# Query slots in another order, a bias carried over the turn, and one VectorE maximum over two PSUM banks

## The chip, the cores and the metric

The kernel is one program on one core of a Trainium2 chip. The metric is the device time of one execution in microseconds. Times before and after are medians over runs.

## What is computed

Two images of 64 x 64 pixels with 64 channels go through a dynamic 3 x 3 convolution, get 77 text tokens behind them (4173 tokens of 64 features, padded to 33 tiles of 128), then a phase memory layer, then a mixture of attention experts with a small feed-forward part. The change lies in the attention of that last layer, cut here to what matters:

```python
sx = jnp.einsum('bsh,ndh->bnsd', x, hl_w) + hl_b[None, :, None, :]
q = jnp.einsum('bnsd,neod->bneso', sx, wq)      # 4 experts per head share k and v
k = jnp.einsum('bnsd,nod->bnso', sx, wk)
v = jnp.einsum('bnsd,nod->bnso', sx, wv)
scores = jnp.einsum('bnesd,bntd->bnest', q, k) * d ** 0.5 + causal
att = jax.nn.softmax(scores, axis=-1)
qkv = jnp.einsum('bnest,bntd->bnesd', att, v)
```

There are 2 x 4 = 8 heads of 16 features, each with 4 experts, and a causal mask. The softmax needs the maximum of each row of scores.

## The kernel before

One *turn* is one head; there are eight. A *row* is a tile of 128 queries with all four experts (33 rows, 0 to 32), and rows are grouped into nine *quads* (`quad_rows`: quad 0 is row 0, quad k is rows 4k - 3 to 4k), taken in ascending or descending order by turns.

For each row the scores are computed twice. First for the maxima: `maxima` (L1331) multiplies the row's queries of one expert with up to 512 keys into one of four PSUM buffers `ps_max`; such a buffer is an *item*, its matmuls are a *chunk*. VectorE reduces each item to a column of `pmax` (`reduce_item`, L1241), and after a row's last item all columns to `nmax` (`reduce_row`, L1249). POOL splits the maximum into three bf16 terms (`split_row`, L1154 to L1160), PE transposes them into a ring bank (`bias_products`, L1344), and ScalarE copies them as three more rows into the queries (`take_bias`, L1187). This is the row's *bias*.

Then the scores proper: one matmul per block of 128 keys and 512 (4 experts x 128) queries (L1381) into one of four ring banks `ps_ring`, from which ScalarE takes the exponential into `prob` (L1203). Four blocks of four rows make a *group*; its value products (L1401, two passes per block) sum into another ring bank, held while the quad is open. At a quad's end ScalarE copies the sums (L1215), PE transposes them (L1409) and VectorE divides (L1275, L1284); that is a fold. Scores use the lower 64 rows of PE's array, maxima the upper 64, so the two run beside each other.

The maxima run ahead of the scores: in a turn the maxima of 17 later rows of its own head (row 13 and rows 17 to 32, `CURRENT`) and then of 16 early rows of the next head (rows 0 to 12 and 16 to 14, `NEXT`) are taken. The last two groups of a turn's value products are carried into the next turn (`PREVIOUS`). The biases are not: the last row's bias is taken in the turn in which its maximum is taken.

Class `Plan` (from L838) sets the order. It simulates the engines at build time with fixed costs and picks, step by step, what PE starts next: a score, a chunk, a bias, a fold or value products ("av"). The lists that come out are followed by each engine word for word in `follow`. A turn begins only when the list of the one before is done. The first maxima, ahead of turn 0, have a list of their own (`opening`), and so has the last turn (`closing`), which takes maxima of 17 rows alone.

The queries lie in SBUF in five slots and one for quad 0 (`slot_of`). A slot shared by two quads is loaded again by SP once the scores of the quad in it are done (`quad_before`, `load_queries`, 6 DMAs each). SP's queue takes these waits in a fixed order, in SP's `follow`.

Of the kernel before, what the change touches and what calls it, by code (L numbers as in the profile page):

```python
# [10 lines left out]
P = 128  # L11
# [35 lines left out]
def build(nc, x, txt, packed, out):  # L47
# [13 lines left out]
    with top:  # L61
# [641 lines left out]
        with ExitStack() as st:  # L703
# [15 lines left out]
            slot_of = lambda k: (QSLOTS, 0, 1, 2, 3, 4, 0, 1, 4)[k]  # L719
# [31 lines left out]
            ps_max = [pb(st, f"ps_max{k}", [P, BANK]) for k in range(BUFFERS)]  # L751
# [86 lines left out]
            class Plan:  # L838
# [10 lines left out]
                def __init__(self, rows, with_weights, shift=0, leaves=False):  # L849
# [4 lines left out]
                    self.n_items, self.shift = len(items), shift  # L854
                    chunks = [(n, row, k, item, c) for n, (row, k, item) in enumerate(items) for c in range(len(item.chunks))]
                    self.bank_of, self.use_before = {("sums", QUADS - 1, PREVIOUS): 0}, {}
                    jobs, folds = [], []
# [9 lines left out]
                    whole = False  # L867
# [52 lines left out]
                    def bias_from():  # L920
                        if n_bias >= len(rows) or rows[n_bias] not in split_at:
                            return never
                        return max(split_at[rows[n_bias]], free_at[bank()])
# [6 lines left out]
                    while True:  # L930
# [25 lines left out]
                        elif kind == "chunk":  # L956
# [6 lines left out]
                            if c == len(item.chunks) - 1:  # L963
                                vector = max(vector, lower + self.THROUGH) + 62 + 1.048 * item.columns
                                read_at[n] = vector + self.SIGNAL
                                self.steps.append(("max", row[0], k, row[1]))
                                if n_chunk == len(chunks) or chunks[n_chunk][1] != row:
                                    vector += self.ROWMAX
                                    self.steps.append(("rowmax", row[0], 0, row[1]))
                                    split_at[row] = vector + self.SPLIT  # L970
                        else:
                            now = max(base + (0 if whole else self.SWITCH), start)
                            whole = True
                            if kind == "bias":
                                row = rows[n_bias]
# [7 lines left out]
                            elif kind == "fold":  # L983
# [3 lines left out]
                                upper = lower = now + self.FOLD  # L987
                                vector = max(vector, upper + self.THROUGH) + self.SUM
# [19 lines left out]

            opening = Plan([(i, NEXT) for i in early_rows], False)
# [5 lines left out]
            class Turn:  # L1015
# [12 lines left out]
                def row_slot(self, n):  # L1028
                    return (n + self.odd) % 2
# [22 lines left out]
            with nc.Block() as block:  # L1052
                @block.sync
                def _(sp):
# [43 lines left out]
                    def follow(t):  # L1098
# [649 lines left out]
```

## Time and profile before

| | us |
|---|---|
| median of 3 runs | 3775.11 (3759.51, 3775.11, 3800.28) |
| the profiled execution, its own time | 3751.82 |
| its span in the profile | 3750.0 |
| mean granted TensorE clock, share of the full one | 0.923 |

The profile is one execution; its 1.8 us beside the span are start and end. PE is TensorE's matmuls, PEld its weight loads, DVE is VectorE, ACT ScalarE, POOL GpSimd, SPq SyncE's DMA issues. Durations of matmuls include the pipeline, so two that overlap count twice what PE's array gives. "[0.33 <-PE x L1]" behind a row is idle time of the engine ahead of it and what ended it. The attention stage runs from about 390 to 3512 us.

### The profile page before, as it was taken

How to read it: one execution, taken by the hardware profiler on the slowest of the kernel's cores; microseconds unless marked ns; L12 is line 12 of the kernel's file. 1: busy time of each engine (PE TensorE's matmuls, PEld its weight loads, DVE VectorE, ACT ScalarE, POOL GpSimd, SP SyncE). 2: the span in 40 equal slices, each digit the busy share in tenths (PEclk: the TensorE clock that was granted, in tenths of full speed). 3: DMA queues.
4: the chain of work that ended last, by engine and by line, in shares of the span. 5: the costliest groups of instructions: out<-in, count | busy, mean ns of one | idle time of the engine just before them, and what ended most of it. 6: DMA issues, size and time to landing. Idle time of an engine off the chain costs nothing. (4 is left out here: it accounts for less than half of the span.)

```text
span 3750.0 us, 62779 instructions
## 1 busy us (share of the span) xinstructions
PE 3293.4 (88%) x23239; PEld 1172.4 (31%) x23239; DVE 3203.6 (85%) x5508; ACT 2681.3 (72%) x5083; POOL 289.1 (8%) x1130
## 2 busy tenths in 40 slices
PE   5596799999999999989999999899999999999713
PEld 1273233233323332323333333233333233332303
DVE  7447789988998899889988998899899988994396
ACT  3404068887888788878887888788878887888611
POOL 5100100010001000100010001000100010000000
PEclk8768589999999999999999999999999999999955
DMA  1103100001000000000000000100000000000001
GB/s 63 28 1 106 58 17 10 5 5 30 10 6 5 27 12 5 6 27 9 10 6 26 10 10 5 27 10 10 5 26 10 10 6 22 1 6 1 1 0 23
DMA packets 52408, 61.09 MB, mean 16 GB/s; under 512 B 20693, under 2 KB 47317, under 8 KB 50261
## 3 DMA queue, kind: packets, MB, share of 16 engines
q1 hardware_dynamic: 52085, 56.90, 5.3%
q8 instruction: 189, 3.10, 0.3%
q14 instruction: 134, 1.10, 0.1%
HBM read 40.46 MB, written 16.40 MB: 15 GB/s over the span
## 5 line engine op out<-in xcount | busy, mean ns | idle before, releaser
L1241 DVE TENSOR_REDUCE pmax<-ps_max 128x1 f32<-128x512 f32 (+2 forms) x4488 | 2725.5, 681 | 227.7 <-PE ps_max L1331 201.0
L1203 ACT ACTIVATE prob<-ps_ring 128x512 f32<-128x512 f32 x4488 | 2312.5, 606 | 367.2 <-PE ps_ring L1381 313.2
L1381 PE MATMUL ps_ring<-query,keys 51*128 51x512 f16 x4480 | 1440.1, 384 | 49.4 <-ACT prob L1203 28.0
L1401 PE MATMUL ps_ring<-prob,vhead 128*32 128x512 f32 x8976 | 1217.3, 618 | 18.0 <-issue 9.3
L1331 PE MATMUL ps_max<-keys,query 48*128 48x512 f16 (+2 forms) x4128 | 1012.3, 344 | 44.7 <-DVE pmax L1241 12.3
L1381 PEld LDWEIGHTS ps_ring<-query,keys 51*128 51x128 f16 x4480 | 343.1, 93 | 1068.8 <-ACT prob L1203 861.3
L1331 PEld LDWEIGHTS ps_max<-keys,query 48*128 48x128 f16 x4128 | 300.3, 94 | 332.5 <-DVE pmax L1241 272.2
L1331 PE MATMUL ps_max<-ahead,query 48*128 48x512 f16 (+2 forms) x1760 | 366.6, 320 | 23.3 <-DVE pmax L1241 14.5
L1401 PEld LDWEIGHTS ps_ring<-prob,vhead 128*32 128x32 f32 x8976 | 192.9, 109 | 326.8 <-issue 272.6
L1154 POOL CAST mpart<-nmax 128x4 bf16<-128x4 f32 x264 | 53.3, 202 | 2702.1 <-DVE nmax L1249 2702.1
L1187 ACT ACTIVATE query<-ps_ring 3x512 f16<-3x512 f32 x256 | 150.5, 588 | 139.7 <-PE ps_ring L1344 138.3
L1331 PEld LDWEIGHTS ps_max<-ahead,query 48*128 48x128 f16 x1760 | 128.2, 97 | 167.2 <-DVE pmax L1241 138.2
L1344 PEld LDWEIGHTS ps_ring<-identb,mpart 128*32 128x32 bf16 x1056 | 76.3, 99 | 169.5 <-issue 97.3
L1344 PE MATMUL ps_ring<-identb,mpart 128*32 128x128 bf16 x1056 | 106.5, 227 | 24.3 <-POOL mpart L1160 24.2
L1215 ACT ACTIVATE osum<-ps_ring 128x512 f32<-128x512 f32 (+1 forms) x72 | 42.9, 596 | 100.0 <-PE ps_ring L1401 98.9
L1275 DVE RECIPROCAL rden<-ps_ring 128x16 f32<-128x16 f32 (+1 forms) x72 | 17.6, 244 | 96.6 <-PE ps_ring L1409 96.3
L1589 PE MATMUL ps<-con,mix 128*128 128x128 f32 x33 | 8.3, 428 | 88.4 <-DVE mix L1517 88.4
L1336 PE MATMUL ps_max<-mask_r,mask_a 64*128 64x256 bf16 x264 | 74.0, 280 | 0.0
L1383 PE MATMUL ps_ring<-mask_r,mask_a 64*128 64x256 bf16 x264 | 73.2, 277 | 0.0
L1337 PE MATMUL ps_max<-mask_r,mask_b 64*128 64x256 bf16 x264 | 72.9, 276 | 0.0
L1384 PE MATMUL ps_ring<-mask_r,mask_b 64*128 64x256 bf16 x264 | 72.3, 274 | 0.0
L116 ACT ACTIVATE attn<-attn 128x1536 f32<-128x1536 f32 (+1 forms) x6 | 8.0, 1371 | 89.9 <-DVE attn L104 89.9
(199 smaller groups left out, 1675.4 us busy)
## 6 DMA issues: line engine op xcount, KB each, us to landing
query<-queries_scratch SPq DMA_DIRECT2D x384, 64.0 KB, 2.5
queries_scratch<-part SPq DMA_DIRECT2D x4, 2112.0 KB, 6.6
keys<-keys_scratch SPq DMA_DIRECT2D x16, 192.0 KB
keys_scratch<-part SPq DMA_DIRECT2D x1, 2112.0 KB, 6.7
con<-packed_dram SPq DMA_DIRECT2D x1, 2068.0 KB, 9.7
x_sb<-x_dram SPq DMA_DIRECT2D x2, 1024.0 KB, 8.6
tokens_scratch<-acc SPq DMA_DIRECT2D x8, 256.0 KB, 2.0
out_dram<-mix SPq DMA_DIRECT2D x2, 1024.0 KB
```

Source lines behind the costliest of these rows:

```text
L1154: nc.gpsimd.tensor_copy(diag[0], nmax[:, slot, :]).then_inc(s.split, 1)
L1187: nc.scalar.activation(queries_of(i)[BIAS:BIAS + 3], ps_ring[plan.bank_of[step]][BIAS:BIAS + 3, :].rearrange("p (e s) -> p e s", e=NE), AC ...
L1203: nc.scalar.activation(prob[:, n % NP, :], ps_ring[plan.bank_of[step]][:, :], ACT.Exp, scale=float(HD) ** 0.5 / PRODUCT).then_inc(now.exp_ ...
L1241: nc.vector.tensor_reduce(dst, src, AX.X, ALU.max).then_inc(s.max_read, 1)
L1331: last = nc.tensor.matmul(ps_max[buffer][:, col0:col0 + w], queries_of(i)[UP:UP + TERMS3, e], source[UP:UP + TERMS3, key0:key0 + w], start ...
L1336: nc.tensor.matmul(o[:, :, 64:P], mask_a[UP:P, :], mask_r[UP:P, :, :], start=False, stop=False)
L1337: last = nc.tensor.matmul(o[:, :, 0:64], mask_b[UP:P, :], mask_r[UP:P, :, :], start=False, stop=True)
L1344: last = nc.tensor.matmul(bank[BIAS:BIAS + 32, e * P:(e + 1) * P], mpart[:, slot, e * 32:(e + 1) * 32], identb[:, :], start=True, stop=True)
L1381: last = nc.tensor.matmul(o, keys[0:KM, j * P:(j + 1) * P], queries_of(i)[0:KM], start=True, stop=(j < i))
L1383: nc.tensor.matmul(o[:, :, 0:64], mask_a[0:UP, :], mask_r[0:UP, :, :], start=False, stop=False)
L1384: last = nc.tensor.matmul(o[:, :, 64:P], mask_b[0:UP, :], mask_r[0:UP, :, :], start=False, stop=True)
L1401: last = nc.tensor.matmul(ps_ring[plan.bank_of[("sums", quad_of(ii), at)]][32 * q:32 * q + 32, :], vhead[:, jj, :], prob[:, nblock[(ii, jj ...
```

## The change

1. Quad 7's queries go into slot 2, which quad 3 uses, and no longer into slot 1, which quad 2 uses. SP's waits and loads are put in the order that follows from it.
2. The bias of the last early row (row 14) of the next head is taken in the next turn, at least 3.1 us into the planner's count, and no longer at the end of its own. PE, ScalarE and the slot numbers of the maximum follow.
3. The four buffers of maxima become one tensor of four banks. Where the planner finds two items of 512 columns of experts e and e + 1 (same keys, same row) in buffers b and b + 1, both full when VectorE could start on the first, one `tensor_reduce` over both banks takes two columns of `pmax`, waits for both and frees both.

```diff
-            slot_of = lambda k: (QSLOTS, 0, 1, 2, 3, 4, 0, 1, 4)[k]
+            slot_of = lambda k: (QSLOTS, 0, 1, 2, 3, 4, 0, 2, 4)[k]
...
-            ps_max = [pb(st, f"ps_max{k}", [P, BANK]) for k in range(BUFFERS)]
+            ps_maxima = pb(st, "ps_maxima", [P, BUFFERS * BANK])
+            ps_max = [ps_maxima[:, k * BANK:(k + 1) * BANK] for k in range(BUFFERS)]
...
                     if with_weights:
                         jobs = [(len(groups) - CARRY + c, PREVIOUS) for c in range(CARRY)]
                         jobs += [(g, CURRENT) for g in range(len(groups) - (CARRY if leaves else 0))]
+                        biases = [(early_rows[-1], PREVIOUS)] + (rows[:-1] if leaves else rows)
+                        split_at[biases[0]] = 3100.0
...
                             if c == len(item.chunks) - 1:
-                                vector = max(vector, lower + self.THROUGH) + 62 + 1.048 * item.columns
+                                ready = lower + self.THROUGH
+                                if self.steps and newest == (row, k - 1) and ready <= newest_start and self.joins(row, k - 1):
+                                    self.joined.add(newest)
+                                    vector += 1.048 * item.columns
+                                    read_at[n - 1] = vector + self.SIGNAL
+                                    newest = None
+                                else:
+                                    newest, newest_start = (row, k), max(vector, ready)
+                                    vector = newest_start + 62 + 1.048 * item.columns
+                                    self.steps.append(("max", row[0], k, row[1]))
                                 read_at[n] = vector + self.SIGNAL
-                                self.steps.append(("max", row[0], k, row[1]))
...
+                def joins(self, row, k):
+
+                    return k % 2 == 0 and k + 1 < row[0] // 4 * NE and (self.max_number[(row, k)] + self.shift) % BUFFERS < BUFFERS - 1
+
...
-                        for quad in range(QSLOTS + 1, QUADS - 1):
-                            sp.wait_ge(qk_mm, quad_end[quad_before(quad, False)])
-                            load_queries(t.head, quad)
+                        sp.wait_ge(qk_mm, quad_end[quad_before(6, False)])
+                        load_queries(t.head, 6)
                         if leaves:
-                            sp.wait_ge(qk_mm, quad_end[quad_before(3, True)])
-                            load_queries(next_head, 3)
+                            sp.wait_ge(qk_mm, quad_end[quad_before(2, True)])
+                            load_queries(next_head, 2)
+                        sp.wait_ge(qk_mm, quad_end[quad_before(7, False)])
+                        load_queries(t.head, 7)
+                        if leaves:
                             clear(t)
                             sp.wait_ge(qk_mm, quad_end[quad_before(4, True)])
                             load_queries(next_head, 4)
-                        sp.wait_ge(qk_mm, quad_end[quad_before(QUADS - 1, False)])
-                        load_queries(t.head, QUADS - 1)
+                        sp.wait_ge(qk_mm, quad_end[quad_before(8, False)])
+                        load_queries(t.head, 8)
                         if leaves:
-                            for quad in (1, 2):
+                            for quad in (1, 3):
                                 sp.wait_ge(qk_mm, quad_end[quad_before(quad, True)])
                                 load_queries(next_head, quad)
...
+                    def reduce_two(n, buffer, slot, item, s):
+                        dve.wait_ge(s.max_mm, n + 2)
+                        e0, u0 = item.places[0][0:2]
+                        nc.vector.tensor_reduce(pmax[:, slot, e0:e0 + 2, u0],
+                                                ps_maxima[:, buffer * BANK:(buffer + 2) * BANK].rearrange("p (a c) -> p a c", a=2),
+                                                AX.X, ALU.max).then_inc(s.max_read, 2)
```

## Rows read from the trace of the kernel before

**Rows 1.** The page: busy time, share of the span and instructions by engine

```profile
PE 3293.4 (88%) x23239; PEld 1172.4 (31%) x23239; DVE 3203.6 (85%) x5508; ACT 2681.3 (72%) x5083; POOL 289.1 (8%) x1130
```

**Rows 2.** Tile qfirst, first score of each turn: duration ns min/median/max, first and last start

```profile
L1381 PE MATMUL ps_ring<-qfirst,keys x8: 580/604/606, 484.2 to 3146.6; 51*128 51x512 f16 x8
```

**Rows 3.** Waits in one turn, 856 to 1240 us: us in total, times, longest

```profile
PEld ps_max L1331 <- DVE pmax L1241: 47.6, 121, 0.7
...
DVE pmax L1241 <- PE ps_max L1331: 24.6, 12, 11.1
```

**Rows 4.** Timeline in long rows: start us, us, engine line op [idle before <-releaser]

```profile
1499.87 17.42 DVE L1241 TENSOR_REDUCE pmax<-ps_max 128x1 f32<-128x512 f32 x29
...
1505.47 2.06 ACT L1203 ACTIVATE prob<-ps_ring 128x512 f32<-128x512 f32 x4 [0.32 <-PE ps_ring L1381]
...
1505.98 0.09 PEld L1331 LDWEIGHTS ps_max<-keys,query 48*128 48x128 f16 x1 [0.50 <-DVE pmax L1241]
1506.12 0.09 PEld L1381 LDWEIGHTS ps_ring<-query,keys 51*128 51x128 f16 x1
...
1506.44 1.07 PE L1401 MATMUL ps_ring<-prob,vhead 128*32 128x512 f32 x8
...
1507.86 2.06 ACT L1203 ACTIVATE prob<-ps_ring 128x512 f32<-128x512 f32 x4 [0.33 <-PE ps_ring L1381]
```

**Rows 5.** Timeline in the closing turn, behind its last maximum: nothing on VectorE

```profile
3446.36 2.06 ACT L1203 ACTIVATE prob<-ps_ring 128x512 f32<-128x512 f32 x4 [0.32 <-PE ps_ring L1381]
...
3448.75 2.06 ACT L1203 ACTIVATE prob<-ps_ring 128x512 f32<-128x512 f32 x4 [0.33 <-PE ps_ring L1381]
```

**Rows 6.** Exponentials behind quad 8's maxima, two turns: ACT busy (count), clock, DMA, GB/s

```profile
1138.44:1237.00 98.56, 73.82 (x144) 0.98 0.04 11
3420.00:3508.70 88.70, 74.03 (x144) 1.00 0.00 1
```

**Rows 7.** Timeline around the largest idle time of VectorE in a turn

```profile
1149.47 0.17 DVE L1249 TENSOR_REDUCE nmax<-pmax 128x4 f32<-128x8 f32 x1
...
1154.45 3.94 SPq L1070 DMA_DIRECT2D query<-queries_scratch  x6
...
1155.24 4.12 PE L1401 MATMUL ps_ring<-prob,vhead 128*32 128x512 f32 x24 [0.62 <-ACT prob L1203]
...
1160.78 2.48 DVE L1241 TENSOR_REDUCE pmax<-ps_max 128x1 f32<-128x512 f32 x4 [11.14 <-PE ps_max L1331]
```

**Rows 8.** Timeline at the end of a turn and the start of the next

```profile
1236.69 0.27 PE L1384 MATMUL ps_ring<-mask_r,mask_b 64*128 64x256 bf16 x1
...
1240.02 0.59 PE L1344 MATMUL ps_ring<-identb,mpart 128*32 128x128 bf16 x4 [3.06 <-POOL mpart L1160]
...
1240.34 1.98 PE L1401 MATMUL ps_ring<-prob,vhead 128*32 128x512 f32 x8
...
1242.25 0.60 PE L1381 MATMUL ps_ring<-qfirst,keys 51*128 51x512 f16 x1
...
1243.42 1.89 DVE L1241 TENSOR_REDUCE pmax<-ps_max 128x1 f32<-128x512 f32 x3 [4.65 <-PE ps_max L1331]
```

**Rows 9.** Opening and turn's end: busy (count) PE PEld DVE ACT POOL, clock, DMA, GB/s

```profile
391.00:482.00 91.00, 84.46 (x312) 29.94 (x310) 86.48 (x155) 8.82 (x15) 12.59 (x62) 0.50 0.11 30
1236.00:1243.40 7.40, 4.34 (x32) 1.71 (x30) 2.73 (x6) 2.31 (x6) 0.82 (x4) 0.77 0.12 30
```

**Rows 10.** Groups by form: VectorE reading PSUM, and one long reduction from SBUF

```profile
L1241 DVE TENSOR_REDUCE pmax<-ps_max 128x1 f32<-128x512 f32 x3840 | 2332.0, 681 | 199.1 <-PE ps_max L1331 196.2
...
L1241 DVE TENSOR_REDUCE pmax<-ps_max 128x4 f32<-128x512 f32 x392 | 257.6, 682 | 26.6 <-PE ps_max L1337 22.6 <-PE ps_max L1331 3.2
...
L1505 DVE TENSOR_REDUCE mix<-prodg 128x528 f32<-128x2112 f32 x8 | 29.5, 3684 | 0.3
...
L385 DVE TENSOR_TENSOR state<-state,ps 64x64 f32<-64x64 f32 x64 | 13.9, 217 | 3.2 <-PE ps L461 2.2
...
L364 DVE TENSOR_TENSOR att<-ps,con 128x512 f32<-128x512 f32 x16 | 10.2, 681 | 2.9 <-PE ps L448 2.9
```

More of the change, by code:

```diff
@@ L853, in __init__ @@
                     self.max_number = {(row, k): n for n, (row, k, _) in enumerate(items)}
-                    self.n_items, self.shift = len(items), shift
+                    self.n_items, self.shift, self.joined = len(items), shift, set()
                     chunks = [(n, row, k, item, c) for n, (row, k, item) in enumerate(items) for c in range(len(item.chunks))]
                     self.bank_of, self.use_before = {("sums", QUADS - 1, PREVIOUS): 0}, {}
-                    jobs, folds = [], []
+                    jobs, folds, biases = [], [], rows
                     free_at, held, before = [0.0] * RING, [False] * RING, [None] * RING
@@ L866, in __init__ @@
                         held[0], before[0] = True, ("sums", QUADS - 1, PREVIOUS)
-                    whole = False
+                    whole, newest, newest_start = False, None, 0.0
                     n_score = n_chunk = n_job = n_bias = n_fold = 0
@@ L920, in bias_from @@
                     def bias_from():
-                        if n_bias >= len(rows) or rows[n_bias] not in split_at:
+                        if n_bias >= len(biases) or biases[n_bias] not in split_at:
                             return never
-                        return max(split_at[rows[n_bias]], free_at[bank()])
+                        return max(split_at[biases[n_bias]], free_at[bank()])
                     def fold_from():
@@ L974, in __init__ @@
                             if kind == "bias":
-                                row = rows[n_bias]
+                                row = biases[n_bias]
                                 step = (kind, row[0], 0, row[1])
@@ L987, in __init__ @@
                                 upper = lower = now + self.FOLD
+                                newest = None
                                 vector = max(vector, upper + self.THROUGH) + self.SUM
@@ L1026, in signals_of, with row_number, row_slot @@
                     return self.then if at == PREVIOUS else self.now
-                def row_slot(self, n):
-                    return (n + self.odd) % 2
+                def row_number(self, i, at):
+                    return self.before.order[(i, NEXT)] if at == PREVIOUS else self.plan.order[(i, at)]
+                def row_slot(self, n, at=0):
+                    return (n + self.odd + (1 if at == PREVIOUS else 0)) % 2
                 def item_buffer(self, n):
@@ L1183, in _, with take_bias @@
                 def _(act):
-                    def take_bias(plan, step, s):
-                        kind, i, j, at = step
-                        act.wait_ge(s.bias_mm, plan.order[(i, at)] + 1)
+                    def take_bias(n, i, bank, s):
+                        act.wait_ge(s.bias_mm, n + 1)
                         nc.scalar.activation(queries_of(i)[BIAS:BIAS + 3],
-                                             ps_ring[plan.bank_of[step]][BIAS:BIAS + 3, :].rearrange("p (e s) -> p e s", e=NE),
+                                             ps_ring[bank][BIAS:BIAS + 3, :].rearrange("p (e s) -> p e s", e=NE),
                                              ACT.Copy).then_inc(s.bias_in, 1)
@@ L1205, in follow @@
                             elif kind == "bias":
-                                take_bias(plan, step, now)
+                                take_bias(t.row_number(i, at), i, plan.bank_of[step], t.signals_of(at))
                             elif kind == "read":
@@ L1221, in _ @@
                         if step[0] == "bias":
-                            take_bias(opening, step, signals[1])
+                            take_bias(opening.order[(step[1], NEXT)], step[1], opening.bank_of[step], signals[1])
                     all_turns(act, follow)
@@ L1258, in follow @@
                                 n = plan.max_number[((i, at), j)]
-                                reduce_item(n, t.item_buffer(n), t.row_slot(plan.order[(i, at)]), max_items(i)[0][j], now)
+                                reduce = reduce_two if ((i, at), j) in plan.joined else reduce_item
+                                reduce(n, t.item_buffer(n), t.row_slot(plan.order[(i, at)]), max_items(i)[0][j], now)
                             elif kind == "rowmax":
@@ L1305, in wait_for_use @@
                         elif use[0] == "bias":
-                            pe.wait_ge(s.bias_in, plan.order[(use[1], use[3])] + 1)
+                            pe.wait_ge(s.bias_in, plan.order[(use[1], NEXT if use[3] == PREVIOUS else use[3])] + 1)
                         elif use[0] == "sums":
@@ L1372, in follow @@
                             elif kind == "bias":
-                                n = plan.order[(i, at)]
-                                bias_products(n, t.row_slot(n), bank, now)
+                                n = t.row_number(i, at)
+                                bias_products(n, t.row_slot(n, at), bank, t.signals_of(at))
                             elif kind == "score":
```

4 lines of the change are left out of this document (3 added, 1 removed).

## The prediction, made before the changed kernel ran

> **What bounds the kernel now.** I read the page's busy times first, then the waits of one turn, a timeline of the long rows, the end of the last turn, and the two places where VectorE stands idle longest. A change of 1% (38 us) is about what a measurement of this kernel can tell from none.
>
> The page makes PE and VectorE look alike: 88% and 85% of the span [rows 1]. PE's share is made of overlapping, modelled matmul ends, so it says little. The attention stage is eight turns; the first scores of turns 0 and 7 lie (3146.6 - 484.2) = 2662.4 us apart, so a turn takes 380.3 us [rows 2]. That is where the change acts.
>
> In the long rows VectorE looks like the bound: 29 maxima in one piece without a gap, (17.42 - 0.08) / 29 = 0.598 us each (0.681 us of work, of which 0.083 overlaps the next), 2.39 us for the four of a group, and PE waits for a buffer 121 times a turn, 47.6 us [rows 3, 4]. But a second loop has the same length. ScalarE starts the four exponentials of a group at 1505.47 and the next four at 1507.86: 2.39 us for 2.06 us of work, then 0.33 idle. Its parts: the fourth score starts 0.65 us after the first exponential (1506.12), when that one's bank comes free; 0.32 later, at 1506.44, the value products start and keep PE about 0.99; the next score is ready for ScalarE 0.43 behind them, at 1507.86. That is 0.65 + 0.32 + 0.99 + 0.43 = 2.39 [rows 4]. The wait for VectorE at 1505.98 is over 0.14 us before the wait for the bank ends. So VectorE has no say in that loop.
>
> The closing turn proves it. Behind its last maximum VectorE does nothing, and the groups still start 2.39 us apart (3446.36, 3448.75), with the same 0.33 idle [rows 5]. The same 144 exponentials took 98.56 us in a middle turn, with maxima and 15 of the 16 bias steps of the next head's rows in between, and 88.70 us in the closing turn, with neither; the difference, 9.86 us, is 0.66 per bias step [rows 6]. The maxima cost the scores nothing. I take the loop of scores, exponentials, ring banks and value products as the bound of a turn, and VectorE as a close second.
>
> **Slot order of the queries.** Per turn this moves two loads of 6 DMAs. Before, quad 2 of the next head waits until quad 7's scores are done; VectorE finishes row 4 at 1149.64 and gets its next maximum at 1160.78: 11.14 us idle of 24.6 per turn, of which 3.94 is the issue of six DMAs [rows 3, 7]. After, quad 2 may be loaded early (slot 1 is its own), and the same load delay falls on quad 3, behind 30 more items (rows 8 to 5), 30 x 0.598 = 18 us of maxima; so that wait shrinks to nothing, or to a few us if the scores are no faster. The price: quad 7's maxima now need the end of quad 3's scores, about 25 groups or 60 us into a turn, while VectorE reaches them after 186 items, 111 us: 50 us of cover. SP's later waits (next head's quad 4, quad 8, clearing) have tens of us too. But the 11.14 are VectorE's, not the scores'. During them PE goes on scoring; what it loses is clock: 24 value products (three groups) take 4.12 us there and a group at full rate 1.0, so 1.1 us [rows 7, 4]. I count half of that per turn, 0.5 x 7 = 4 us (bounds 0 and 8), since other changes of quad may do the same without a stall. If VectorE decided, it would be 11.14 x 7 = 78 us.
>
> **Carried bias.** Seven turn ends (between the eight turns; the opening keeps its wait). PE ends the last score's mask by about 1236.9, waits 3.06 us for the last row's maximum and POOL's split, does the bias at 1240.02, then two value groups of which the first takes 1.98 us at a fallen clock (granted 0.77 on average of this stretch, the full level being 1.0, 2.4 GHz), and the next turn's first score starts at 1242.25 [rows 8, 9]. After, the value products start at about 1236.9, take 1.0 us, and the score starts at 1237.9: 4.35 us earlier. The bias step isn't gone; it costs 0.66 later in the turn. Net 3.7 us, x 7 = 26 us. Bounds: the wait alone less nothing (3.06 x 7 = 21 us), and the whole 4.65 us of idle time of VectorE plus the clock's 0.9 (39 us) [rows 8]. What is late next? The next keys and quad 5's queries are issued by SP only behind the last score, so they don't move; quad 5 is wanted after the 14 items of row 13, at least 14 x 0.598 = 8.4 us in, and its loads are the last of 14 DMAs of about 0.66 us each (six in 3.94), 9.2 us, and have then to land, 2.5 us by the page: some 3 us too late at worst, 20 us in all. Since three value groups and the carried bias share PE with row 13, I take 0.
>
> **Pairs of maxima.** A pair must start at buffer 0, 1 or 2. A turn has 480 full-width items, 240 pairs of experts. In a row whose first item falls on an even buffer all fit, in the others every second: going through the rows by hand, 177 or 183 a turn, with opening and closing 1440 of 1920. The planner also asks that both be full when the first could start. The trace has no 1024-wide maximum. From two PSUM operations of VectorE, 64 columns in 217 ns and 512 in 681, a column takes 1.036 ns and 512 more 0.530 us; a pair then costs 0.598 + 0.530, 0.07 less than two [rows 10, 4]. Bounds: no saving at all, and the whole fixed part of one instruction, 0.681 - 512 x 0.001036 = 0.15. A far bound on the other side is the reduction that takes 3684 ns for 2112 columns, 1.74 ns each, 0.29 lost per pair; but that one has 528 outputs, and four outputs against one cost nothing here (682 and 681 ns), so I leave it out of the sum [rows 10]. At most 1440 x 0.07 = 101 us of VectorE's work go. The Trainium skill, "Vector Engine (DVE) Microarchitecture Reference", section 5.2, gives about 75 ns of fixed cost per instruction; by that it would be an estimated 108 us, the same picture.
>
> On the path almost none of it counts: the loop of ScalarE stays 2.39 us when VectorE needs 2.25 (both pairs of four) to 2.32 (one). Only ahead of the first turn, where no scores run, does VectorE set the pace (86.48 busy of 91 us) [rows 9]: 39 possible pairs x 0.07 = 2.7, I take 2 us.
>
> Against it: two buffers come free together, later for the first. PE then has two chunks of 0.22 us to place, and where the second lands between the fourth score and the value products, the group is 0.22 longer. In the steady pattern they fit beside other scores or into the idle time of about 0.4 us ahead of the fourth score [rows 4]. I take 0; bounds minus 10 (smoother) and plus 75 us.
>
> **Sum.** 26 + 4 + 2 = 32 us. The profiled execution took 3751.8 us; it would be 3720. The median of the runs shown is 3775.1, 0.6% longer; I take the same 32 off it: **3743 us**, 0.8% faster. Its own range is 3715 to 3765.
>
> **Rivals.**
> *VectorE decides after all.* For it: its gapless maxima, 47.6 us of waits for its buffers and the 11.14 us stall [rows 3, 4, 7]. Then 78 + 4.65 x 7 = 33 + 101 = 212 us go: 3563 us. Against it: rows 5 and 6. A part of it is likelier: the planner's list is made anew, and if pairs let it fill a fifth of ScalarE's 0.33 us in half of the 1120 groups, 37 us more go: 3706 us. The Trainium skill, "VectorE: DVE Perf Modes", section "Rules for kernel authors", tells to minimise the count of operations; it speaks for this rival, and the trace agrees on the overhead (0.07 us) but not on who waits for it.
> *Pairs slow PE (the other side).* PE works strictly in the list's order. Chunks that slip in ahead of the value products cost 0.22 us each; the gain of 32 us is gone from 145 of 1120 groups on (13%), and at 35% (392 groups, 86 us) the time is 3775 - 32 + 86 = 3829 us. For it: later, lumped releases, and PE's waits for buffers in nearly each group already [rows 3]. Against: the planner times the chunks itself.
> *Few pairs are taken.* If VectorE has slack, the second is seldom full when the first starts. Then VectorE stays at 0.598 each and the time is the forecast's, 3745 us.
>
> **How the numbers follow.** Forecast 0.50, few pairs 0.06 (same time), VectorE decides in full 0.08, in part 0.20, pairs slow PE 0.16. Faster by over 1% (below 3737): a quarter of the first two, 0.14, and 0.28, together 0.42. Slower by over 1%: most of the slow case, 0.12. The rest, 0.46, lies within 1%. The range leaves out the full first rival and the worst of the slow one: 3665 to 3795 us.
>
> **What the changed profile would show.** Right: turns of about 376 us; the first score of a turn within 2 us of the last one before it, no 3 us wait for POOL there; VectorE not idle for quad 7's end behind row 4; its busy time down by the pairs taken, its idle time up by as much; and groups in long rows still 2.39 us apart with 0.3 us of ScalarE idle. Wrong: groups closer than 2.35 us (VectorE had been the bound), or many longer than 2.5 (pairs in PE's way), or a new wait behind row 13 or at quad 3.

## The result, and the profile after

| | before | after |
|---|---|---|
| median of the runs compared | 3758.5 us (20 runs, 3725.8 to 3800.3) | 3720.2 us (20 runs, 3692.1 to 3765.3) |
| ratio, 95% interval | 1 | 0.9901 (0.9876 to 0.9927) |
| span of the profiled execution | 3750.0 | 3711.4 |
| mean granted clock | 0.923 | 0.930 |

The kernel became 1.0% faster. The ratio leaves out executions more than 1.5% above the fastest of the same kernel (one of the 20 after), so it isn't exactly that of the medians. The forecast of 3743 us stood on the three runs shown then (median 3775.1). In this comparison the kernel before has a median 16.6 us lower; of the 22.8 us between forecast and result, 16.6 are that and 6.2 are the change, which took off 38.3 instead of 32.

Where the 38.6 us of the two spans went: first the first scores of the turns, in the kernel after.

```profile
L1411 PE MATMUL ps_ring<-qfirst,keys x8: 386/387/603, 493.7 to 3107.4; 51*128 51x512 f16 x8
```

A turn takes (3107.4 - 493.7) / 7 = 373.4 us against 380.3 [rows 2]: 7 x 6.95 = 48.7 us less. Against it stand 3.4 us more in the opening (first maximum's matmul to first score, 97.4 against 94.0), 6.1 us by which the opening began later (396.3 against 390.2 us; the code ahead of it is the same, and in the profiled executions with this code it began anywhere from 363.7 to 397.0 us, so a part of any difference between two spans is this alone), and 0.6 us in the closing turn: 48.7 - 10.1 = 38.6. So the change itself is worth 44.7 us in this pair of profiles.

The page after: busy times by engine.

```profile
PE 3294.1 (89%) x23239; PEld 1168.5 (31%) x23239; DVE 3164.7 (85%) x4741; ACT 2684.0 (72%) x5083; POOL 289.2 (8%) x1130
```

VectorE has 5508 - 4741 = 767 instructions and 38.9 us less to do, and its share stays 85% [rows 1]: the median of one reduction by form says what became of the pairs.

```profile
L1269 DVE TENSOR_REDUCE pmax<-ps_maxima 128x1 f32<-128x512 f32 x2306 | 1445.4, 681 | 107.0 <-PE ps_maxima L1361 104.3
L1253 DVE TENSOR_REDUCE pmax<-ps_maxima 128x2 f32<-128x1024 f32 x767 | 923.2, 1217 | 62.7 <-PE ps_maxima L1361 61.6
```

767 pairs were taken of 1440 that fit: 39 in the opening, 94 in each turn, 70 in the closing one. A pair takes 1217 ns, 536 more than one item (681). Spread over all pairs, 38.9 us are 0.051 us of busy time each.

The end of the same turn as in rows 8, after (start us, us, engine line op):

```profile
1234.38 0.27 PE L1414 MATMUL ps_ring<-mask_r,mask_b 64*128 64x256 bf16 x1
...
1234.58 1.07 PE L1431 MATMUL ps_ring<-prob,vhead 128*32 128x512 f32 x8
...
1235.58 0.39 PE L1411 MATMUL ps_ring<-qfirst,keys 51*128 51x512 f16 x1
...
1236.33 1.89 DVE L1269 TENSOR_REDUCE pmax<-ps_maxima 128x1 f32<-128x512 f32 x3 [8.24 <-PE ps_maxima L1361]
```

From the last score's mask to the next turn's first score it is 1.20 us (1235.58 - 1234.38), against 1242.25 - 1236.69 = 5.56 [rows 8]. I call this the gap. The wait for POOL is gone, and the group at a fallen clock takes 1.07 instead of 1.98. VectorE now stands idle 8.24 us here: its last maximum ended at 1228.09, 6.3 us *ahead of* the last score's mask. Before, it ended 2.1 us behind it (1243.42 - 4.65 = 1238.77).

VectorE behind row 4, after, where it stood idle for 11.14 us [rows 7]:

```profile
1153.54 0.17 DVE L1277 TENSOR_REDUCE nmax<-pmax 128x4 f32<-128x12 f32 x1
1153.63 2.35 DVE L1253 TENSOR_REDUCE pmax<-ps_maxima 128x2 f32<-128x1024 f32 x2
1158.32 2.48 DVE L1269 TENSOR_REDUCE pmax<-ps_maxima 128x2 f32<-128x512 f32 x4 [2.34 <-PE ps_maxima L1361]
```

The stall is gone; 2.34 us is the longest one there. VectorE's idle time went to the turn's end, where PE no longer waits for it. The long rows, after:

```profile
1439.41 2.06 ACT L1224 ACTIVATE prob<-ps_ring 128x512 f32<-128x512 f32 x4 [0.33 <-PE ps_ring L1411]
1439.92 0.09 PEld L1361 LDWEIGHTS ps_maxima<-keys,query 48*128 48x128 f16 x1 [0.51 <-DVE pmax L1269]
...
1441.80 2.06 ACT L1224 ACTIVATE prob<-ps_ring 128x512 f32<-128x512 f32 x4 [0.33 <-PE ps_ring L1411]
```

Groups still start 2.39 us apart with 0.33 of ScalarE idle, as in rows 4.

One more thing shows at two of the seven turn ends, before and after alike. The middle turns are a loop of three rounds with two turns each (`Fori`, L1064 after). At its two jumps back PE stands idle, waiting for nothing that the trace shows. After, the end of turn 2:

```profile
1610.31 1.93 PE L1431 MATMUL ps_ring<-prob,vhead 128*32 128x512 f32 x8 [3.69 <-issue]
```

The gaps of the seven ends, before: 5.65, 5.56, 10.08, 5.51, 10.79, 5.24, 5.56 us, together 48.4; after: 1.19, 1.20, 5.82, 1.19, 5.85, 1.20, 1.20, together 17.7. So 30.7 of the 48.7 us lie at the turn ends, and 18.0 (2.6 a turn) among the scores.

### The profile page after: what moved, and what is told of

Same layout as the page of the kernel before. It is cut to its first block and busy times, and to the rows that moved or that the text cites. A ratio compares the mean times of both kernels' runs of the same rounds, so it can differ in the third digit from the quotient of the medians.

```text
span 3711.4 us, 62774 instructions
## 1 busy us (share of the span) xinstructions
PE 3294.1 (89%) x23239; PEld 1168.5 (31%) x23239; DVE 3164.7 (85%) x4741; ACT 2684.0 (72%) x5083; POOL 289.2 (8%) x1130
## 5 line engine op out<-in xcount | busy, mean ns | idle before, releaser
L1269 DVE TENSOR_REDUCE pmax<-ps_maxima 128x1 f32<-128x512 f32 (+2 forms) x2954 | 1846.0, 681 | 140.0 <-PE ps_maxima L1361 115.0
L1431 PE MATMUL ps_ring<-prob,vhead 128*32 128x512 f32 x8976 | 1197.7, 608 | 12.8 <-issue 7.4
L1361 PE MATMUL ps_maxima<-keys,query 48*128 48x512 f16 (+2 forms) x4128 | 1003.5, 342 | 32.2 <-DVE pmax L1253 6.8
L1253 DVE TENSOR_REDUCE pmax<-ps_maxima 128x2 f32<-128x1024 f32 x767 | 923.2, 1217 | 62.7 <-PE ps_maxima L1361 61.6
L1361 PEld LDWEIGHTS ps_maxima<-keys,query 48*128 48x128 f16 x4128 | 296.4, 93 | 330.8 <-DVE pmax L1269 213.6
L1361 PE MATMUL ps_maxima<-ahead,query 48*128 48x512 f16 (+2 forms) x1760 | 366.7, 321 | 25.8 <-DVE pmax L1269 10.1
L1361 PEld LDWEIGHTS ps_maxima<-ahead,query 48*128 48x128 f16 x1760 | 128.3, 98 | 167.1 <-DVE pmax L1269 91.8
L1366 PE MATMUL ps_maxima<-mask_r,mask_a 64*128 64x256 bf16 x264 | 74.1, 281 | 0.0
L1367 PE MATMUL ps_maxima<-mask_r,mask_b 64*128 64x256 bf16 x264 | 73.1, 277 | 0.0
```

What stands on the lines that cost most here:

```text
L1253: nc.vector.tensor_reduce(pmax[:, slot, e0:e0 + 2, u0], ps_maxima[:, buffer * BANK:(buffer + 2) * BANK].rearrange("p (a c) -> p a c", a=2) ...
L1269: nc.vector.tensor_reduce(dst, src, AX.X, ALU.max).then_inc(s.max_read, 1)
L1361: last = nc.tensor.matmul(ps_max[buffer][:, col0:col0 + w], queries_of(i)[UP:UP + TERMS3, e], source[UP:UP + TERMS3, key0:key0 + w], start ...
L1366: nc.tensor.matmul(o[:, :, 64:P], mask_a[UP:P, :], mask_r[UP:P, :, :], start=False, stop=False)
L1367: last = nc.tensor.matmul(o[:, :, 0:64], mask_b[UP:P, :], mask_r[UP:P, :, :], start=False, stop=True)
L1431: last = nc.tensor.matmul(ps_ring[plan.bank_of[("sums", quad_of(ii), at)]][32 * q:32 * q + 32, :], vhead[:, jj, :], prob[:, nblock[(ii, jj ...
```

## The experiments

Which edit did it? My theory was: the carried bias nearly alone (3.7 a turn), slot order 0.5, pairs nothing. Four kernels do one part or leave one out. All are the kernel after with parts taken back. The cuts show the line that decides; what follows from it (SP's order of loads, the numbers of bias steps) goes with it and is left out at "...".

**e1, carried bias alone** (old slots, no pairs):

```diff
-            slot_of = lambda k: (QSLOTS, 0, 1, 2, 3, 4, 0, 2, 4)[k]
+            slot_of = lambda k: (QSLOTS, 0, 1, 2, 3, 4, 0, 1, 4)[k]
...
-                    return k % 2 == 0 and k + 1 < row[0] // 4 * NE and (self.max_number[(row, k)] + self.shift) % BUFFERS < BUFFERS - 1
+                    return False
...
```

> The kernel before with only the bias of the last early row carried into the next turn (old slots, no pairs). If the score loop of PE and ScalarE sets the turn, as forecast: seven turn ends lose the 3.06 us wait and the slow value group and pay the bias back, 3.7 us each, 26 us less than before (ratio 0.993), turns of 376.6 us. If VectorE set the turn, its idle time of 4.65 us at each end would go instead, 33 us, and more could follow from the two other parts only. If the planner's list changes elsewhere, the turn differs from 376.6 by more than 1 us.

**e2, slot order alone** (no pairs, bias at the end of its own turn):

```diff
-                        biases = [(early_rows[-1], PREVIOUS)] + (rows[:-1] if leaves else rows)
-                        split_at[biases[0]] = 3100.0
...
-                    return k % 2 == 0 and k + 1 < row[0] // 4 * NE and (self.max_number[(row, k)] + self.shift) % BUFFERS < BUFFERS - 1
+                    return False
...
```

> The kernel before with only the new slot order of the queries. Score loop theory: the 11 us stall of VectorE behind row 4 goes, VectorE is idle later instead, and the turn is shorter by 0 to 1.1 us (the clock that fell during the stall), 0 to 8 us in all (ratio 0.998 to 1.000). VectorE theory: 11.14 us a turn, 78 us in all (ratio 0.979).

**e3, pairs alone** (both of the others taken back; 751 pairs are joined):

```diff
-            slot_of = lambda k: (QSLOTS, 0, 1, 2, 3, 4, 0, 2, 4)[k]
+            slot_of = lambda k: (QSLOTS, 0, 1, 2, 3, 4, 0, 1, 4)[k]
...
-                        biases = [(early_rows[-1], PREVIOUS)] + (rows[:-1] if leaves else rows)
-                        split_at[biases[0]] = 3100.0
...
```

> The kernel before with only the pairs of maxima. Score loop theory: nothing in the turns, and 3.5 us more ahead of the first turn, where the changed kernel's trace has PE at half its clock not filling pairs in time (93.59 us instead of 90.14): ratio 1.000 to 1.002. VectorE theory: some 100 pairs a turn at 0.07 us, 50 us less in all (ratio 0.987). Pairs in PE's way: more than 1 us a turn longer, ratio over 1.003.

**e4, no pairs** (slots and carried bias):

```diff
-                    return k % 2 == 0 and k + 1 < row[0] // 4 * NE and (self.max_number[(row, k)] + self.shift) % BUFFERS < BUFFERS - 1
+                    return False
```

> The changed kernel without pairs (new slots and carried bias). The changed kernel's turns are 373.4 us. Score loop theory: the same turns within 1 us, and the opening back at 90.1 us, so 3.5 us less than the changed kernel, ratio to before 0.989. VectorE theory: the 2.6 us a turn beyond my sum of the turn ends come from the pairs, so turns of 376 us and a ratio of 0.994.

Measured. A turn is from the rows of `qfirst`, the gap is the mean of seven, "scores" is the turn less its gap. "Low" is the time that TensorE's clock was at its lower level (1.2 GHz) in the seven turns together: in windows of about 10 us, a window with mean granted clock c counts 2 x (1 - c) of its length, since the level is either 0.5 or 1.0. Opening is first maximum's matmul to first score, closing is the last turn's first score to its last division.

| kernel (runs) | ratio (95%) | turn | gap | scores | low | opening | closing |
|---|---|---|---|---|---|---|---|
| before | 1 | 380.3 | 6.9 | 373.4 | 109 | 94.0 | 366.2 |
| e1 carried bias (12) | 0.9928 (0.9893 to 0.9963) | 377.4 | 2.4 | 375.0 | 107 | 93.9 | 370.1 |
| e2 slots (6) | 0.9897 (0.9845 to 0.9949) | 374.3 | 2.4 | 371.9 | 49 | 94.0 | 363.9 |
| e3 pairs (12) | 1.0053 (1.0019 to 1.0088) | 382.4 | 7.0 | 375.4 | 141 | 97.3 | 370.0 |
| e4 slots, bias (6) | 0.9886 (0.9831 to 0.9942) | 372.3 | 2.5 | 369.8 | 31 | 93.7 | 370.6 |
| after, all three (20) | 0.9901 (0.9876 to 0.9927) | 373.4 | 2.5 | 370.9 | 35 | 97.4 | 366.8 |

By the timed runs, e3 is apart from all others, but the intervals of e1, e2, e4 and the kernel after overlap. What follows about them is read from one profile each (two for e4 and, by e9, for the turns of the kernel after).

The theory falls for the slot order: alone it takes 6.07 us off a turn, the carried bias alone 2.94, both together 8.04. Both reach the same gap of 2.4, so they overlap: either is enough to remove the wait at the turn's end. The planner had counted part of it: its own lengths of a turn are 367.0 us before, 363.9 with the carried bias, 364.1 with the slots and 362.6 with both. The traces say how. The slots alone, end of the same turn:

```profile
1235.55 1.06 PE L1429 MATMUL ps_ring<-prob,vhead 128*32 128x512 f32 x8
...
1236.55 0.39 PE L1409 MATMUL ps_ring<-qfirst,keys 51*128 51x512 f16 x1
...
1237.29 1.89 DVE L1267 TENSOR_REDUCE pmax<-ps_maxima 128x1 f32<-128x512 f32 x3 [9.24 <-PE ps_maxima L1359]
```

VectorE, which had no 11 us stall in this turn, ended its last maximum at 1228.05, 7.5 us ahead of these value products and 7.3 ahead of the last score's mask (1235.35); the bias is done within the turn and nobody waits. The carried bias alone:

```profile
1213.10 0.39 PE L1409 MATMUL ps_ring<-qfirst,keys 51*128 51x512 f16 x1
...
1213.80 0.17 DVE L1275 TENSOR_REDUCE nmax<-pmax 128x4 f32<-128x20 f32 x1
...
1214.04 0.20 POOL L1174 CAST mpart<-nmax 128x4 bf16<-128x4 f32 x1 [8.26 <-DVE nmax L1275]
```

Here the last row's maximum is still 0.7 us *behind* the new turn's first score, and it does no harm. The bias comes back as work: the scores take 1.5 us longer (375.0 against 373.4), where I had put 0.66.

The gap is not all that the slot order does. From e1 to e4 only the slot order changes and the gap stays, and still the turn falls by 5.1 us (377.4 to 372.3), all of it among the scores. What falls with it is the low time, from 107 to 31 us. Half of e1's lies 280 to 306 us into the turns (51 us, against 10 in e4), where VectorE stalls in e1 (12.18 us in this turn) and not in e4. The same 20 us of a turn, 286 us behind its start, in e1 and then in e4: window, us, then busy us (count) of PE, PEld, DVE, ACT, POOL, then the granted clock, DMA's share and GB/s.

```profile
1123.60:1143.60 20.00, 19.22 (x96) 6.61 (x100) 7.47 (x15) 12.73 (x25) 0.90 (x5) 0.74 0.08 21
```
```profile
1130.90:1150.90 20.00, 18.92 (x160) 7.95 (x164) 17.92 (x33) 16.04 (x32) 2.46 (x12) 1.00 0.07 21
```

PE is busy for as long in both, but ScalarE gets 25 operations' worth of scores in the one and 32 in the other. (PE's 96 matmuls against 160 differ by the maxima too, of which few run during the stall.)

What a us at the lower level costs, the first two rows show, in which the same lists ran twice: 0.46 and 0.47 us. The other rows, of lists that differ, have 0.45 to 0.49. If PE's work alone set the pace, it would be 0.5, since a us at half the clock does half of a us's work.

| compared | low, us more | time, us more |
|---|---|---|
| e4 and e12 (same kernel), seven turns | 6 | 2.9 |
| after and e9 (same lists there), seven turns | 14 | 6.4 |
| before and e3, seven turns | 32 | 14.3 |
| e4 and e1, seven turns | 75 | 35.7 |
| closing turn, e2 and e4 | 13.6 | 6.7 |

The closing turns, e2's with no low time and e4's:

```profile
3110.90:3474.80 363.90, 343.15 (x2419) 102.72 (x2415) 263.83 (x473) 304.29 (x588) 14.75 (x70) 1.00 0.02 6
```
```profile
3080.80:3451.40 370.60, 349.02 (x2423) 104.52 (x2419) 264.04 (x474) 304.72 (x589) 14.63 (x70) 0.98 0.02 6
```

At 0.47 us each, the 60 us less of low time in e2 are an estimated 28 of the 42 us that it takes off seven turns; the wait (3.06 x 7 = 21, less the bias that is now done inside the turn) is the rest. In e1 the low time stays and only the wait goes. Why the clock falls less often with the new order isn't shown beyond this, that half of e1's low time lay at the stall.

**Pairs** cost, wherever they are added: 2.0 us a turn on the kernel before, 1.1 on e4, and 3.4 us in the opening. In the opening, the last row's full items on VectorE in the kernel after, 9.59 us for 15 items:

```profile
481.35 2.35 DVE L1253 TENSOR_REDUCE pmax<-ps_maxima 128x2 f32<-128x1024 f32 x2
484.34 4.78 DVE L1253 TENSOR_REDUCE pmax<-ps_maxima 128x2 f32<-128x1024 f32 x4 [0.65 <-PE ps_maxima L1361]
489.04 1.90 DVE L1269 TENSOR_REDUCE pmax<-ps_maxima 128x2 f32<-128x512 f32 x3
```

and the same row before, without a gap:

```profile
472.33 9.05 DVE L1241 TENSOR_REDUCE pmax<-ps_max 128x1 f32<-128x512 f32 x15
```

Two pairs that were both ready take 2.35 us, so the first of them 2.35 - 1.22 = 1.13 us, 0.063 less than two single items at 0.598. Four in a row take 4.78, (4.78 - 1.22) / 3 = 1.19 each: the saving is gone, and ahead of them stand 0.65 us of waiting for PE. I read it as PE having two banks to refill after each joint release, at a granted clock of 0.50 (the 1.2 GHz level) in the whole opening. The next run tests the opening by itself.

**e9, pairs in the turns alone:**

```diff
-                    return k % 2 == 0 and k + 1 < row[0] // 4 * NE and (self.max_number[(row, k)] + self.shift) % BUFFERS < BUFFERS - 1
+                    return self.weights > 0 and k % 2 == 0 and k + 1 < row[0] // 4 * NE and (self.max_number[(row, k)] + self.shift) % BUFFERS < BUFFERS - 1
```

> The changed kernel, but no pairs in the list ahead of the first turn; its turns are the changed kernel's, so this is also a second look at them. Theory: the opening (first maximum of row 0 to first score) is back from 97.4 to 94.0 us, and turns are 373.4 us again if their length is the list's; if the 1.1 us that pairs cost a turn is luck of the clock at changes of quad, this second look gives another number, by 1 us or so. Ratio to before 0.989.

The opening is back at 94.0 us. The ratio is 0.9896 (0.9846 to 0.9945), the turn 374.3 us. So the opening's cost is shown in the trace, at 3.4 us; the 0.9 us that the turn differs from the kernel after, with the same order in it, says how far two executions differ, and the low time accounts for it (49 us against 35). **e12** is e4 once more:

> A second look at the kernel with new slots and carried bias and no pairs, to see how far a turn's length differs between two profiles: 372.3 us in the first. If it differs by 1 us or more, the 1.1 us between it and the changed kernel can't be told from that.

3688.9 us, span 3687.2, turn 372.7, opening 93.9: e4's span 3688.8, turn 372.3 and opening 93.7 again. Four profiled executions stand in order: 372.3 and 372.7 without pairs, 373.4 and 374.3 with. Low times are 31, 37, 35 and 49 us; with 0.47 us taken off for each, the two with pairs are an estimated 6 us longer over seven turns than the two without, whichever are compared.

What do the pairs cost in a turn? Windows over the seven turns show it in PE's column (columns as above). Before, pairs alone, no pairs, after:

```profile
484.20:3146.60 2662.40, 2529.44 (x19049) 831.23 (x19049) 2446.53 (x4363) 2192.45 (x4221) 194.10 (x936) 0.98 0.04 12
```
```profile
461.00:3137.70 2676.70, 2565.43 (x19049) 821.59 (x19049) 2413.13 (x3717) 2195.93 (x4221) 192.59 (x936) 0.97 0.04 12
```
```profile
474.70:3080.80 2606.10, 2501.22 (x19045) 829.40 (x19045) 2445.53 (x4363) 2192.39 (x4220) 192.59 (x936) 0.99 0.04 12
```
```profile
493.70:3107.40 2613.70, 2523.93 (x19045) 820.70 (x19045) 2411.71 (x3705) 2195.05 (x4220) 194.17 (x936) 0.99 0.05 12
```

With pairs VectorE is busy 34 us less, and PE is busy 36 us *more* (2565.4 against 2529.4), or 23 (2523.9 against 2501.2), for the same matmuls. An instance, in pairs alone, 16 us into a turn:

```profile
856.76 5.34 PE L1427 MATMUL ps_ring<-prob,vhead 128*32 128x512 f32 x24
```

The granted clock is 0.57 from 856 to 863 us. In the kernel before, the same 24 value products take 3.96 us at this place (at 879.08), at a granted clock of 0.69, and in e4 and the kernel after 2.78 us (at 860.16 and 879.16), at 1.00. So on the kernel before the pairs came with 32 us more at the lower level, and their 14.3 us in the turns are about what that costs (32 x 0.47 = 15). On e4 they came with 4 us more, and there the estimated 6 us stay without the clock. I read them as PE being less evenly fed when buffers come free two at a time; that isn't shown.

**Who bounds the long rows?** Four lighter kernels. e5 reduces only 128 of the 512 columns of each full item, with the exponent scaled down so that it stays finite. e6 takes the exponential over 256 of the 512 queries and leaves the rest of `prob` at 1. e7 does both. e8 is e3 with e6's cut.

```diff
-src, dst = ps_max[buffer][:, 0:item.width], pmax[:, slot, e0, u0:u0 + 1]
+src, dst = ps_max[buffer][:, 0:128], pmax[:, slot, e0, u0:u0 + 1]
```

> The kernel before, its lists unchanged, but each full-width maximum of VectorE reads 128 columns of its 512 (and the exponent's scale is a millionth, so that nothing overflows): a part of the maximum is left out. VectorE then needs about 0.2 us instead of 0.6 for 480 of a turn's 561 items. Score loop theory: groups in long rows stay 2.39 us apart; a turn loses only the wait at its end (at most 3 us of 380.3). VectorE theory: turns fall by tens of us.

```diff
-nc.scalar.activation(prob[:, n % NP, :], ps_ring[plan.bank_of[step]][:, :], ACT.Exp,
+nc.scalar.activation(prob[:, n % NP, 0:256], ps_ring[plan.bank_of[step]][:, 0:256], ACT.Exp,
```

> The kernel before, its lists unchanged, but ScalarE takes the exponential of 256 of 512 columns (the rest of the buffer holds ones): half of the exponentials are left out. The score loop is then 0.21 us shorter, 2.18 us a group, but VectorE needs 2.39. If the two were tied, as the timeline says, the groups stay at 2.39 and the turn at 375 us or more. If only the score loop bound them, the groups fall to 2.2 and the turn by about 28 us.

> Both at once: maxima over 128 columns, exponentials over 256. With the tie of two bounds, only this one gets the groups to about 2.18 us and a turn to about 350 us, far more than the sum of the two alone. If PE's own work bounds the group (0.88 us of scores and 1.0 of value products with switches), it stops at 2.1 us.

> Pairs alone on the kernel before, with exponentials over 256 of 512 columns. If pairs are worth nothing because ScalarE's loop hides them, they are worth their time here: 94 a turn at 0.066 us, 6 us a turn less than the kernel with light exponentials and no pairs. If instead the pairs' order costs PE time, the turn is as long as without pairs or longer.

| kernel | time (before: 3722.9) | turn | groups in long rows |
|---|---|---|---|
| e5 light maxima | 3720.9 | 376.6 | 2.39 |
| e6 light exponentials | 3711.5 | 374.9 | 2.39 |
| e7 both | 3460.9 | 344.5 | 2.18 |
| e8 pairs, light exponentials | 3726.2 | 376.6 | 2.33 and 2.20 |

Light maxima: VectorE idles 1.47 of each 2.39 us, and ScalarE's groups start no earlier.

```profile
1496.86 2.07 ACT L1203 ACTIVATE prob<-ps_ring 128x512 f32<-128x512 f32 x4 [0.33 <-PE ps_ring L1381]
...
1496.89 0.92 DVE L1241 TENSOR_REDUCE pmax<-ps_max 128x1 f32<-128x128 f32 x4 [1.47 <-PE ps_max L1331]
...
1499.25 2.06 ACT L1203 ACTIVATE prob<-ps_ring 128x512 f32<-128x512 f32 x4 [0.32 <-PE ps_ring L1381]
```

Light exponentials: now ScalarE idles (0.90), and VectorE runs gapless, four items to 2.39.

```profile
1489.79 18.14 DVE L1242 TENSOR_REDUCE pmax<-ps_max 128x1 f32<-128x512 f32 x30
...
1495.26 0.94 ACT L1204 ACTIVATE prob<-ps_ring 128x256 f32<-128x256 f32 x3 [0.90 <-PE ps_ring L1382]
...
1497.65 0.94 ACT L1204 ACTIVATE prob<-ps_ring 128x256 f32<-128x256 f32 x3 [0.90 <-PE ps_ring L1382]
```

Both light:

```profile
1493.28 1.25 ACT L1204 ACTIVATE prob<-ps_ring 128x256 f32<-128x256 f32 x4
1495.45 1.25 ACT L1204 ACTIVATE prob<-ps_ring 128x256 f32<-128x256 f32 x4 [0.93 <-PE ps_ring L1382]
```

One alone takes 3.8 or 5.4 us off a turn, both 35.9. These are single runs, and the run of the kernel before that was timed beside them (3722.9) is 28.9 us shorter than its profiled one, which gave the 380.3; so the 3.8 and 5.4 aren't sure, while the 35.9 is far beyond that. The loop of scores and VectorE's four maxima are two bounds of equal length, 2.39 us in the long rows; lifting one shows the other. e8 went the second of the two ways that I had written down: in the long rows pairs do shorten the groups once ScalarE is light, and the turn is still 1.7 us longer than e6's.

**Can the planner do better without pairs?** e10 gives e4's planner durations nearer to the measured ones, e11 a shorter signal delay alone:

```diff
-COPY, EXP, ROWMAX, SUM, SPLIT, SIGNAL, THROUGH, LOAD = 480, 485, 150, 600, 1100, 170, 200, 5000
+COPY, EXP, ROWMAX, SUM, SPLIT, SIGNAL, THROUGH, LOAD = 510, 515, 150, 600, 1100, 140, 200, 5000
```

> New slots and carried bias, no pairs, and in the planner the steps that the trace shows: an exponential every 0.515 us (485 before), a copy 0.510 (480), a signal 0.140 (170). If the planner's costs held PE back, turns get shorter than 372.3 us; if PE's loop with the ring banks sets them, they stay within 1.5 us of it. Groups in long rows stay 2.39 us apart.

```diff
-COPY, EXP, ROWMAX, SUM, SPLIT, SIGNAL, THROUGH, LOAD = 480, 485, 150, 600, 1100, 170, 200, 5000
+COPY, EXP, ROWMAX, SUM, SPLIT, SIGNAL, THROUGH, LOAD = 480, 485, 150, 600, 1100, 100, 200, 5000
```

> The same kernel without pairs, with the planner's signal at 100 instead of 170: banks and buffers look free 0.07 us earlier to it, so it may place the fourth score and the value products in another order. The planner's own count of a turn falls by 8.7 us. If that is only its arithmetic, turns stay at 372 us; if the new order closes part of ScalarE's 0.33 us, groups come under 2.39 us and turns under 368.

e10: 1.0046 (1.0015 to 1.0077), turn 380.9, 8.6 us longer than e4's at the same gaps. e11: 0.9892 (0.9823 to 0.9960), turn 371.7, no different from e4, though the planner's own count of a turn had fallen from 362.6 to 354.0. Of the 8.6 us the plan itself has 3.0 (365.6 against 362.6). Counting the exponentials done since the start of turn 2 puts most of e10's further loss there between 270 and 310 us into it, where rows become short. Its trace has:

```profile
1543.53 0.61 PE L1374 MATMUL ps_ring<-identb,mpart 128*32 128x128 bf16 x4
...
1545.45 3.64 PE L1431 MATMUL ps_ring<-prob,vhead 128*32 128x512 f32 x16
...
1549.55 0.59 ACT L1208 ACTIVATE query<-ps_ring 3x512 f16<-3x512 f32 x1 [4.79 <-PE ps_ring L1374]
```

and in windows, columns as above:

```profile
1538.00:1543.00 5.00, 4.42 (x41) 1.93 (x37) 4.97 (x10) 4.57 (x9) 0.82 (x4) 1.00 0.01 3
1543.00:1550.70 7.70, 7.70 (x41) 2.26 (x41) 4.25 (x8) 1.78 (x4) 0.82 (x4) 0.56 0.18 52
```

Two groups of value products stand ahead of a bias in the list and a third behind it (e4's list has one ahead of it there). The clock has fallen before they start: the bias at 1543.53 already takes 0.61 us, where 0.39 is usual at the full level, and the granted clock is 0.50 from 1543.5 to 1545.4 us. ScalarE waits 4.79 us for the next bias. In turn 2 of e12 the same stretch has a clock of 1.00, though its turn 1 falls to 0.78 there (290 to 300 us into it), so this is one instance and not the whole. The whole is in the low time: 104 us over e10's seven turns against 31 and 37. At 0.47 us each that is an estimated 4.9 us a turn, with the plan's 3.0 together 7.9 of 8.6. A list that counts 3 us more in the plan costs 8.6 on the chip: the planner has one clock, and the chip has two.

## Why the prediction was right, and where it was not

*The total* was right (0.8% forecast, 1.0% measured), and the turn less so: 376 forecast, 373.4 measured. That the total came out is in part luck: the slot order was booked far too low, the carried bias on top of it and the pairs too high.

*The bound* (the loop of 2.39 us, VectorE second): half right. The groups stayed at 2.39, and light maxima changed nothing there. But "VectorE has no say" was too strong: it ties, as e6 and e7 show. It also had a say at the turn's end, by when its last maximum came.

*Slot order*: the term that was mis-sized. I counted 0.5 us a turn for the clock (4 in all, bounds 0 and 8); alone it gave 6.07 a turn, 42 us. Two steps failed. The first is "the 11.14 are VectorE's, not the scores'". While PE's scores went on, those 11 us moved the last maximum from 7.3 us ahead of the last score's mask (e2) to 2.1 us behind it, and so made the 3.06 us wait that I booked under the carried bias alone. I had both numbers [rows 7, 8] and didn't join them. The second is the size of "what it loses is clock": the kind of loss was right, but I sized it by one group of value products, while the low time fell by 60 us over seven turns (75 on top of the carried bias), an estimated 4 to 5 us a turn.

*Carried bias*: the mechanism was right. At a turn end without a jump back the gap fell by 4.36 us (5.56 to 1.20), forecast 4.35. As a sole change it gave 2.94 a turn, 21 us, forecast 26: the returning bias and what it displaces cost 1.5, not 0.66. (The 0.66 itself had put 9.86 us down to bias steps alone, while the clock was 0.98 in the one stretch and 1.00 in the other [rows 6]: some 4 us of low time, an estimated 1.9 of the 9.86.) On top of the slot order it still gives 2.0 (374.3 to 372.3; 1.6 by e12), although the wait was gone already. The planner counts 1.5 of that, and the low time is 12 to 18 us less; nothing more was shown of them. No new wait showed up behind row 13.

*Pairs*: count and price came out as weighed (53% of those that fit, 0.063 us saved each; forecast 0.07), and so did their worth on the path, near nothing. The Trainium skill, "Vector Engine (DVE) Microarchitecture Reference", section 5.2, puts the fixed cost of an instruction at about 75 ns. This trace has 63 for two pairs back to back, and 51 as the mean over all. The opening failed: I took 2 us off it, since VectorE set the pace; it got 3.4 longer. The step that failed is that VectorE's busy share means it alone is waited for: it waited for PE once pairs were there. And in the turns I had 0 where 0.7 to 2 us are lost, 5 to 14 us in all; that is the rival "pairs slow PE", real and small, and on the kernel before it came through the clock.

*The two jumps back* were not in the prediction. They are in both kernels and change nothing in the difference.

The best kernel here by its numbers is the new slot order and the carried bias without pairs (0.9886), but its interval overlaps that of the kernel after, so by the timed runs it isn't told apart from it. The two profiled spans, 3688.8 and 3687.2 against 3711.4, mislead: 15.3 and 19.9 us of the difference are an earlier start of the opening. From there to the end of the closing turn it is 3070.4 and 3073.7 us against 3077.9: 7.5 and 4.2 less, of which the opening gives 3.7 and 3.5, the turns 7.6 and 4.7, and the closing turn, with 13.6 us at the lower clock against 3.5, takes back 3.8 and 4.0.

## What to carry to other kernels

A stall of an engine that isn't the bound still shifts all that the engine does later: follow it to the next place where the bound waits for that engine, before you book it at nothing. Add up how long TensorE's clock was at its lower level before you compare two schedules: here that sum explains more than the waits do. Compare stretches, not spans, when the code ahead of them starts at a different time in each execution. Where one cut doesn't help, make the other too, and then both: two bounds of the same length hide each other. Joining two operations saves their fixed cost and hands back two buffers late; here it took 39 us off VectorE's work and made the kernel no faster.

## What the runs showed of the hardware

- One reduction over two adjacent PSUM banks runs on at the rate of one bank: 1217 ns for 1024 columns against 681 for 512, 1.05 ns for each column more.
- A jump back of the program's loop cost PE 3.2 to 5.6 us in which it waited for nothing shown, at both jumps in each of the fourteen profiles; where the loop is entered or left there was at most 0.15 us of it.
- The same 24 value products, 15 to 16 us into the same turn, take 2.78, 3.96 or 5.34 us in different kernels, at granted clocks of 1.00, 0.69 and 0.57.
- Kernels with nearly the same matmuls had TensorE's clock at its lower level for 31 to 141 us of seven turns, and the same kernel for 31 and 37 us in two executions. A us of that cost 0.45 to 0.5 us of time, in turns and in the closing turn.
